# A mixture stage that runs each expert on its chosen 224 tokens instead of on all 1792

**Trace summary.** How to read it: one execution, slowest core, us unless ns; L and a number is a source line. 1 busy time by engine, 2 the same in 40 slices (tenths; PEclk the granted TensorE clock), 3 DMA queues, 4 the chain that set the end, 5 groups by cost and what they waited for, 6 DMA issues and landing times. The chain is left out here.

```text
span 1709.6 us, 45413 instructions
## 1 busy us (share of the span) xinstructions
PE 1470.5 (86%) x17550; PEld 1040.7 (61%) x17550; DVE 979.9 (57%) x2228; ACT 863.5 (51%) x1409; POOL 303.3 (18%) x346
## 2 busy tenths in 40 slices
PE   5985589999999999999999499978869766689997
PEld 3773146666666666666667377757736434558886
DVE  3553567777777777777764556655535333452213
ACT  1443146666666666666667522234427454543431
POOL 3212133332222233332220300012100000200000
PEclk9875589999999999999999699989979898599999
DMA  4003223333333333333320200073018995300000
GB/s 103 1 0 114 64 74 99 94 92 96 100 100 98 85 93 92 94 92 97 100 60 2 75 1 1 0 199 96 0 57 229 241 249 152 123 1 2 1 0 22
DMA packets 65813, 136.87 MB, mean 80 GB/s; under 512 B 29936, under 2 KB 39520, under 8 KB 64768
## 3 DMA queue, kind: packets, MB, share of 16 engines
q1 hardware_dynamic: 65664, 134.67, 28.6%
HBM read 89.44 MB, written 0.92 MB: 53 GB/s over the span
## 5 line engine op out<-in xcount | busy, mean ns | idle before, releaser
L883 DVE TENSOR_REDUCE c_thirds<-c_ring 112x1 f32<-112x500 f32 x768 | 481.1, 669 | 185.4 <-PE c_ring L760 184.8
L965 ACT ACTIVATE c_P<-c_psE 125x896 f32<-125x896 f32 x384 | 348.7, 921 | 150.6 <-PE c_psE L803 150.3
L760 PE MATMUL c_ring<-c_Kst,c_Qst 64*112 64x500 f16 x768 | 195.4, 407 | 44.7 <-DMA c_Qst<-c_zeros 14.9
L717 POOL TENSOR_TENSOR c_k_hi<-c_keys_f,c_one 128x500 f16<-128x500 f32 x96 | 97.9, 1020 | 510.2 <-ACT c_keys_f L940 409.8
L803 PEld LDWEIGHTS c_psE<-c_Qst,c_Kst 64*125 64x125 f16 x3072 | 121.4, 134 | 92.6 <-ACT c_P L965 59.9
L815 PE MATMUL c_psO<-c_P,c_V 125*32 125x168 f32 x3072 | 168.9, 313 | 0.0
L803 PE MATMUL c_psE<-c_Qst,c_Kst 64*125 64x112 f16 x3072 | 166.9, 228 | 1.0 <-ACT c_P L965 1.0
L760 PEld LDWEIGHTS c_ring<-c_Kst,c_Qst 64*112 64x112 f16 x768 | 70.8, 129 | 98.4 <-DVE c_thirds L883 46.8
L1640 ACT ACTIVATE m_hidden<-m_psH,m_b 128x448 f32<-128x448 f32 x128 | 74.9, 633 | 100.8 <-PE m_psH L1570 100.6
L751 PE MATMUL c_ring<-c_ctxT,c_wk 128*128 128x500 f32 x192 | 116.0, 690 | 6.6 <-DMA c_ctxT<-in_ctxT 5.6
L1579 PEld LDWEIGHTS m_psY<-m_w,m_hidden 128*112 128x112 f32 x1024 | 115.1, 177 | 3.5 <-issue 1.0
(11 more groups left out here) (275 smaller groups left out, 2343.5 us busy)
## 6 DMA issues: line engine op xcount, KB each, us to landing
c_ctxT<-in_ctxT SPq DMA_DIRECT2D x64, 750.0 KB, 21.5
c_Kst<-c_k_hi SPq DMA_DIRECT2D x256, 93.8 KB
c_rows<-in_ctx SPq DMA_DIRECT2D x32, 672.0 KB
c_Kst<-c_k_lo SPq DMA_DIRECT2D x128, 93.8 KB
c_Qst<-c_q_hi SPq DMA_DIRECT2D x256, 14.0 KB
c_mask<-in_mask SPq DMA_DIRECT2D x32, 82.0 KB
c_rows<-in_ctx SPq DMA_DIRECT2D x32, 78.0 KB
c_Qst<-c_q_lo SPq DMA_DIRECT2D x128, 14.0 KB
```

What stands on the lines that cost most here:

```text
L717: nc.gpsimd.tensor_tensor(k_hi[:, 1 - h, part], keys_f32[:, part], one[:].to_broadcast([128, THIRD]), ALU.mult).then_inc(k_hi_made, 1)
L760: nc.tensor.matmul(ring[units.bank(h, unit)][0:PT, 0:THIRD], Qst[v][strips[half], g, 2 * half:2 * half + 2, :], Kst[v][strips[half], g, TH ...
L883: nc.vector.tensor_reduce(thirds[:, tile, third:third + 1], bank[0:PT, 0:THIRD], AX.X, ALU.max).then_inc(read["max"], 1)
L965: nc.scalar.activation(P[:, c % P_SLOTS, :, :].rearrange("p g (a n) -> p a g n", a=2), psE[0:CHUNK, c % 2, :, 0:2 * GC].rearrange("p a (g ...
```

**Timings so far.**

| what | before |
|---|---|
| time, median of 3 runs (lowest to highest) | 1714.77 us (1712.7 to 1715.6) |
| the profiled execution: its own time, its span | 1711.73 us, 1709.6 us |
| TensorE busy in the span | 1470.5 us (86%) |
| VectorE busy in the span | 979.9 us (57%) |
| ScalarE busy in the span | 863.5 us (51%) |
| router of the last mixture stage, about | 1470 to 1482 us of the span |
| threshold rounds | 1485 to 1521 us |
| biases | 1524 to 1530 us |
| outputs and hidden products of all blocks | 1530 to 1697 us |
| last normalisation and store | 1697 to 1709.6 us |
| TensorE busy, granted clock, 1452 to 1517 us | 44.48 of 65 us, 0.71 |
| TensorE busy, granted clock, 1570 to 1610 us | 40.00 of 40 us, 1.00 |

**Reference program.**

```python
def _L1_ffn_ref(x, Ws, bs, W1, b1, W2, b2):
    N, E = B * S, Ws.shape[1]                 # 1792 tokens, 8 experts
    k = int(1.0 * N / E)                      # 224
    xf = x.reshape(N, D)                      # D = 128
    route_prob = jax.nn.softmax(xf @ Ws + bs, axis=-1).T
    route_vals, routes = jax.lax.top_k(route_prob, k)
    xin = xf[routes]
    h = jax.nn.gelu(jnp.einsum('ekd,edf->ekf', xin, W1) + b1[:, None, :])     # 512 hidden
    out = jnp.einsum('ekf,efd->ekd', h, W2) + b2[:, None, :]
    out = out * route_vals[..., None]
    final = jnp.zeros((N, D)).at[routes.reshape(-1)].add(out.reshape(-1, D))
    return final.reshape(B, S, D)
# then: x = _layernorm(x + _L1_ffn_ref(x, ...))
```

**Change tried.** Each expert gets its 224 tokens in dense form. A running count over `chosen` along a tile and a product with `before` across tiles give each chosen token its rank (1 to 224) within its expert, and 0 to the others. For an expert, VectorE compares the ranks with the numbers 1 to 224 to make 16 0/1 matrices `pick` (112 tokens x 224 places), and TensorE gathers by 16 products with the high and 16 with the low f16 part of `x`. Hidden layer and outputs run on 224 columns. The outputs are scaled by 16, split in a high part (ScalarE) and a low part (VectorE), and put back by 64 products of 128 columns with 0/1 matrices `place` (112 places x 1792 tokens, two halves), which VectorE makes from the ranks that the DMA wrote to DRAM and read back to all partitions. VectorE adds the result to `x` times the gate, as before. In the router, 16 bias products become one. The hidden products between the rounds are gone, and the rounds, the blocks and the experts are written out without loops.

```diff
+            def gather(e):
+                wait_pos(pe, x_moved, e)
+                for part, rows in enumerate((x_hi, x_lo)):
+                    for t in range(PAIRS):
+                        if part == 0 and t % 4 == 0:
+                            pe.wait_ge(pick_made, 4 * e + t // 4 + 1)
+                        mm = nc.tensor.matmul(psG[:, CHOICE * part:CHOICE * (part + 1)], rows[:, t, :],
+                                              pick[e % 2][:, t, :], start=(t == 0), stop=(t == PAIRS - 1))
+                mm.then_inc(g_ready, 1)
+            def hidden_of(e):
+                pe.wait_ge(x_moved, e + 1)
+                tokens = [chosen_x[e % 2][:, CHOICE * part:CHOICE * (part + 1)] for part in range(2)]
                 for c in range(FC):
+                    if c % 2 == 0:
+                        wait_pos(pe, gelu_made, FC * (e - 1) + c + 2)
+                    for part, (w, half) in enumerate(((w1_hi, 0), (w1_hi, 1), (w1_lo, 0))):
+                        mm = nc.tensor.matmul(psH[c // 2][:, CHOICE * (c % 2):CHOICE * (c % 2 + 1)], w[:, e, c, :],
+                                              tokens[half], start=(part == 0), stop=(part == 2))
...
+            def outputs(e):
+                pe.wait_ge(gelu_made, FC * (e + 1))
+                wait_pos(pe, lo_made, e)
+                for half in range(2):
                     for c in range(FC):
+                        mm = nc.tensor.matmul(psO[0:PT, 128 * half:128 * half + 128],
+                                              hidden[e % 2][:, c, SLOTS * half:SLOTS * (half + 1)], w2[:, e, c, :],
                                               start=(c == 0), stop=(c == FC - 1))
+                mm.then_inc(o_ready, 1)
...
+            def scatter(e):
+                pe.wait_ge(place_made, e + 1)
+                pe.wait_ge(lo_made, e + 1)
+                for k in range(4):
+                    at = 4 + 4 * e + k
+                    pe.wait_ge(y_added, at - 2)
+                    for t in range(4):
+                        tile = 4 * k + t
+                        for half in range(2):
+                            for part in range(2):
+                                mm = nc.tensor.matmul(psY[at % 3][0:PT, 128 * t:128 * t + 128],
+                                                      place[e % 2][:, half, PT * tile:PT * (tile + 1)],
+                                                      parts[e % 2][:, half, part, :],
+                                                      start=(half == 0 and part == 0), stop=(half == 1 and part == 1))
+                    mm.then_inc(y_ready, 1)
 
             core.wait_small(pe, "m1")
-            router_logits(core, pe, ws, psR, bs, logits_ready)
+            nc.tensor.matmul(psR[0:PT, 266:267], tri[0:PT, 0:PT], ones[:, 0:1], start=True, stop=True)
+            nc.tensor.matmul(psR[0:PT, 0:128].rearrange("p (t e) -> p t e", e=E), core.first_row[:, 0:PT],
+                             bs[:].unsqueeze(1).to_broadcast([128, PAIRS, E]), start=True, stop=False)
+            for t in range(PAIRS):
+                mm = nc.tensor.matmul(psR[0:PT, E * t:E * t + E], xT[:, PT * t:PT * (t + 1)], ws[:],
+                                      start=False, stop=(t == PAIRS - 1))
...
             for n in range(ROUNDS):
                 pe.wait_ge(counted, n + 1)
                 nc.tensor.matmul(psR[:, 256:256 + TRIALS], same[:], count[:], start=True, stop=True).then_inc(count_ready, 1)
-                if 1 <= n <= E:
-                    pe.wait_ge(w1_lo_made, n)
-                    hidden_of(0, n - 1)
...
+            pe.wait_ge(scanned, 1)
+            nc.tensor.matmul(psR[:, 267:268], before[:], marks[:, 1, PT - 1:PT], start=True, stop=True).then_inc(offset_ready, 1)
+            pe.wait_ge(rank_made, 1)
+            nc.tensor.transpose(psO[0:PT, 0:128], rank[:], core.ident[:]).then_inc(rank_ready, 1)
...
+            gather(0)
...
             for e in range(E):
+                if e + 1 < E:
+                    gather(e + 1)
+                hidden_of(e)
+                if e == 0:
+                    biases()
+                else:
+                    scatter(e - 1)
+                outputs(e)
+            scatter(E - 1)
...
+            def make_pick(e):
+                wait_pos(dve, g_ready, e - 1)
+                for t in range(PAIRS):
+                    made = vec.tensor_scalar(pick[e % 2][:, t, :], slots[:], rank_of[:, E * t + e:E * t + e + 1], None,
+                                             ALU.is_equal)
+                    if t % 4 == 3:
+                        made.then_inc(pick_made, 1)
+
+            def make_place(e):
+                dve.wait_ge(spread_out[e], 16)
+                wait_pos(dve, y_ready, 4 * e if e >= 2 else 0)
+                for half in range(2):
+                    made = vec.tensor_scalar(place[e % 2][:, half, :], spread[:, e, :], slot_of[:, half:half + 1], None,
+                                             ALU.is_equal)
+                made.then_inc(place_made, 1)
...
+            make_pick(0)
...
+            make_pick(1)
+            for e in range(E):
+                if e + 2 < E:
+                    make_pick(e + 2)
+                if e == 0:
+                    add_biases()
+                else:
+                    add_outputs(e - 1)
+                make_place(e)
+                dve.wait_ge(hi_made, e + 1)
+                vec.scalar_tensor_tensor(parts[e % 2][:, :, 1, :], psO[0:PT, 0:256].rearrange("p (h d) -> p h d", d=D),
+                                         OUT_SCALE, parts[e % 2][:, :, 0, :], ALU.mult,
+                                         ALU.subtract).then_inc(lo_made, 1)
...
+            add_outputs(E - 1)
```

More of the change, by code:

```diff
@@ L996, in chain, with router_logits @@
     return link, wait
-def router_logits(core, pe, w, bank, bias_row, ready):
+def router_logits(core, pe, w, bank, ready):
     nc = core.nc
     for t in range(PAIRS):
[L1003 to L1007, removed]
+        mm = nc.tensor.matmul(bank[0:PT, E * t:E * t + E], core.xT[:, PT * t:PT * (t + 1)], w[:], start=True, stop=True)
     mm.then_inc(ready, 1)
@@ L1088, in _ @@
             core.wait_small(pe, "m0")
-            router_logits(core, pe, wg, psR, None, logits_ready)
+            router_logits(core, pe, wg, psR, logits_ready)
             for n, (chosen, made) in enumerate(((first, first_made), (second, second_made))):
@@ L1502, in choosing_experts @@
     ROUNDS, TRIALS = BITS // AT_ONCE, 2 ** AT_ONCE - 1
+    SLOTS = CHOICE // 2
+    OUT_SCALE = 16.0
     core.measured = PAIRS - 4
@@ L1506, in choosing_experts @@
         ws, bs, b1 = (core.small[f"m1_{n}"] for n in ("ws", "bs", "b1"))
+        tri, ones = core.small["tri"], core.small["ones"]
         w1 = sb("m1_w1", [128, E, FC, 128])
         w1_hi, w1_lo = (sb(f"m1_w1_{n}", [128, E, FC, 128], F16) for n in ("hi", "lo"))
-        x_hi, x_lo = (sb(f"m1_x_{n}", [128, TOK], F16) for n in ("hi", "lo"))
+        x_hi, x_lo = (sb(f"m1_x_{n}", [PT, PAIRS, D], F16) for n in ("hi", "lo"))
         w2 = sb("m1_w2", [128, E, FC, D])
@@ L1526, in choosing_experts @@
         gates = sb("m1_gates", [PT, PAIRS, E])
-        hidden = sb("m1_hidden", [128, E, FC, BLK])
+        steps, steps_sum = (sb(f"m1_{n}", [PT, CHOICE]) for n in ("steps", "steps_sum"))
+        slots = sb("m1_slots", [PT, CHOICE], F16)
+        slot_of = sb("m1_slot_of", [PT, 2])
+        rank = sb("m1_rank", [128, PT])
+        rank16 = sb("m1_rank16", [128, PT], F16)
+        rank_of = sb("m1_rank_of", [PT, 128])
+        flat = nc.dram_tensor("m1_flat", (E, PAIRS, PT), F16, kind="Internal").ap()
+        spread = sb("m1_spread", [PT, E, TOK], F16)
+        pick = [sb(f"m1_pick{k}", [PT, PAIRS, CHOICE], F16) for k in range(2)]
+        place = [sb(f"m1_place{k}", [PT, 2, TOK], F16) for k in range(2)]
+        chosen_x = [sb(f"m1_chosen_x{k}", [128, 2 * CHOICE], F16) for k in range(2)]
+        hidden = [sb(f"m1_hidden{k}", [128, FC, CHOICE]) for k in range(2)]
+        parts = [sb(f"m1_parts{k}", [PT, 2, 2, D], F16) for k in range(2)]
         psR = ps("m1_psR", [128, 512])
-        psH = [ps(f"m1_psH{k}", [128, 512]) for k in range(4)]
-        psY = [ps(f"m1_psY{k}", [128, 512]) for k in range(2)]
+        psG = ps("m1_psG", [128, 512])
+        psH = [ps(f"m1_psH{k}", [128, 512]) for k in range(2)]
+        psO = ps("m1_psO", [128, 512])
+        psY = [ps(f"m1_psY{k}", [128, 512]) for k in range(3)]
         logits_ready, chained, shifted, exp_made, prob_made, pT_ready = (sem(f"m1_{n}") for n in (
@@ L1540, in choosing_experts @@
             "tried_made", "counted", "count_ready", "taken_made", "most_made", "prefix_made", "trial_made"))
-        asked, answered, gatesT_made, gates_ready, gates_made, b2_ready, b2_added = (sem(f"m1_{n}") for n in (
-            "asked", "answered", "gatesT_made", "gates_ready", "gates_made", "b2_ready", "b2_added"))
-        h_ready, gelu_made, y_ready, y_added = (sem(f"m1_{n}") for n in ("h_ready", "gelu_made", "y_ready", "y_added"))
```

(143 more changed lines are left out.)

**Estimate beforehand.** The prediction took TensorE to bound the last stage: experts start near 1526 and end at 1526 + 91 + 4 + 1 = 1622 against 1697, saving 75 us. That gave 1640 us, range 1618 to 1668.

**Outcome.** The kernel now needs 5.1% less time.

| what | before | after |
|---|---|---|
| time, median | 1715.18 us (4 runs, 1712.7 to 1719.69) | 1628.12 us (4 runs, 1623.67 to 1631.43) |
| ratio, 95% interval | | 0.9488 [0.9453, 0.9523] |
| span of the profiled execution | 1709.6 us | 1621.6 us |
| TensorE busy in the span | 1470.5 us | 1364.0 us |
| VectorE busy in the span | 979.9 us | 1016.6 us |

What follows compares the result with a forecast made beforehand.

Steps and rivals of the forecast that it cites:

- TensorE bounds the loop, before and after: Expert loop: TensorE works without a gap from 1530.3 to 1696.6 us, then costs 11.4 us per expert, 91 for eight.
- VectorE's new work, about 10 us for each expert, hides under TensorE: Expert loop: VectorE's additions, picks, places and output parts, 9.3 to 15.1 us per expert, taken as about 10, hidden.
- the high and low part of the outputs: Expert loop: VectorE's splitting of each expert's outputs into two f16 parts, put at 1.2 us.
- the strongest way to a slower kernel: Expert loop: VectorE (15 us) and TensorE (12 us) take turns over shared buffers, ending at 1757 us; slower given 0.02.
- Whether f16 goes faster than f32 on VectorE was left open: VectorE's 0/1 matrices: 0.16 to 0.35 us per pick instruction, 0.6 to 2.0 per place; no row showed f16's speed.
- A scatter product costs 0.085 us: Putting outputs back, 64 products per expert: between 0.054 and 0.10 us each, say 0.085, giving 5.4 us.
- Scan, rank, turn and first pick add 6.5 us ahead of the loop: Selection, before the first gather: the new ranking work and first pick add about 6.5 us.
- TensorE's slow start 3 us: Start of the experts: TensorE, nearly idle in the rounds, starts slowly, +3 us.
- The router's wait halves, -5.5 us: Ahead of the rounds: the router's wait of 12.04 us halves with the bias products gone, -5.5 us.
- The threshold rounds lose 2 us: Threshold rounds ahead of the experts: without a loop or hidden products they shorten by 2 us.
- A last addition of 1 us behind the loop: End of the stage: the closing 1 us in the sum 1526 + 91 + 4 + 1 = 1622.
- Two side sums: Old loop: 32 output and 24 hidden sets said to give 166 us; taking turns, 27 x 8 = 216, ending at 1757.

**Why the prediction was right in its direction and mechanism, and 12 us too high.**

The forecast was 1640 us with a range of 1618 to 1668; the measured 1628.12 us lies inside it. The main cause of the gain: TensorE, which worked without a gap in the expert loop, got half the work. Its loop shrank from 166.49 to 84.89 us, which is 81.6 of the 88.0 us between the two profiled spans. One expert costs it 9.58 us now (scatter 3.57, outputs 1.79, gather 3.07, hidden 1.15), where it cost four sets of outputs of 3.5 to 3.7 us each and three sets of hidden products of 2.3 us each in this loop, some 21 us. Two thirds of the new 9.58 us, 6.6 us, is the moving of tokens, and it still pays.

Step by step:

- *TensorE bounds the loop, before and after.* Right. Before, it was busy for 166.26 of 166.30 us, and VectorE's additions waited 128.0 us for it (the forecast read 91.7 us from a row that holds 96 of the 128 additions). After the change it was busy for 9.58 of a period of 9.58 us, and with 15 of the 32 gather products left out the period fell to between 8.15 and 8.66 us.
- *VectorE's new work, about 10 us for each expert, hides under TensorE.* Right, by less than a microsecond. VectorE's own period is 8.66 us: with the shorter gather it filled 8.66 us without a gap, and with each pick made twice 11.66 us. It came out below 10 us in part because the high and low part of the outputs, put at 1.2 us on VectorE, cost it 0.42 us: the high part is made on ScalarE. The period was the longer of the two engines' work in each of these kernels. If they took turns, as the strongest way to a slower kernel supposed, the two could not both be busy for 9.58 and 8.49 us of the same 9.58 us, as they are after the change; and picks made twice would have added 3.07 us to each period and not 2.1.
- *Whether f16 goes faster than f32 on VectorE was left open, with 0.16 to 0.35 us for a pick and 0.6 to 2.0 for a place.* The measured steps were 0.19 and 0.60 us, near the low ends. From the pick (271 ns, 224 columns) to the place (679 ns, 1792 columns) a column adds 0.26 ns, while the addition of 128 f32 columns alone takes 343 ns. In the Trainium skill, "VectorE: DVE Perf Modes", the section on the perf-mode tier table lists tensor_scalar on bf16 operands in SBUF at the 4x rate. At the 0.96 GHz that the page gives, that is 0.26 ns for a column, as an estimate, and the f16 operands measured here agree with it.
- *A scatter product costs 0.085 us, between its columns alone (0.054) and its weight load in full (0.098).* This is the term that was mis-sized, and the largest part of the miss. 64 products took 3.57 us, 0.056 each: the columns alone, within 0.002 us, with the load hidden. That is 1.8 us for each expert, about 15 us in all, against a forecast that came out 12 us too high. The load itself was even longer than assumed, 130 ns for 112 f16 columns against 99 to 102 ns for the 128 of the gather. In the Trainium skill, "TensorE: Matmul & The Clock Gate", the section on the weight-path perf modes says that the fast weight load wants 128 weights and a type other than FP32. The two load times agree with it in their order, and the step of 0.056 us shows that it made no difference here.
- *Scan, rank, turn and first pick add 6.5 us ahead of the loop, and TensorE's slow start 3 us.* Mis-sized. From the last threshold round to the first product behind the selection (biases before, gather after) took 3.18 us before and 6.36 after, so 3.2 more. The gather starts after four of the sixteen picks. The slow start came inside the loop: the first gather took 4.79 us at a mean granted clock of 0.66, a later one 3.06 at 1.00. The loop's start, put at 1526, came at 1521.
- *The router's wait halves, -5.5 us.* With the router's change alone in the kernel before, the wait fell from 12.09 to 6.54 us, 5.55 less. The profiled execution of the full change shows -7.14, as TensorE's clock was higher for a part of it (0.70 on the mean) and the same products took 4.46 instead of 6.01 us. That was luck of this execution: in three kernels with the same router they took 6.01 us.
- *The threshold rounds lose 2 us with the loop and the hidden products gone.* Wrong: 36.22 us became 36.04. The loop's 0.27 us before each late round went, but the wait for the small product that sums the counts rose from 0.48 to 0.69 us. Without the hidden products between the rounds TensorE was busy for 6.39 of 38.6 us here and the granted clock was 0.50, where it was busy for 24.69 of 39.0 us at 0.81 before. At the lower clock the records of the small product took 0.59 us instead of 0.39. A late round took 3.34 us before and 3.32 after. Two rows of VectorE's timeline, the last round before and after:

```profile
1520.47 0.17 DVE L1678 SCALAR_TENSOR_TENSOR m_taken<-m_psR,m_trial 128x7 int32<-128x7 f32 x1 [0.48 <-PE m_psR L1593]
```

```profile
1514.01 0.17 DVE L1769 SCALAR_TENSOR_TENSOR m_taken<-m_psR,m_trial 128x7 int32<-128x7 f32 x1 [0.69 <-PE m_psR L1665]
```

- *A last addition of 1 us behind the loop.* Mis-sized: the end behind TensorE's last product grew by 2.98 us. Every token's last addition now comes with the last expert, and the statistics for the normalisation behind it. After TensorE's last product VectorE has eight additions and twelve statistics to do, where it had four and four before.
- *Two side sums.* 32 sets of outputs at 3.72 us and 24 hidden sets at 2.3 make 174 us and not the 166 that the forecast names: 3.72 us is the length of the records, and from start to start a set takes 3.5. By the forecast's own terms, taking turns would end near 1765 us and not at 1757. Neither touches the 1640 us.

So the forecast put the loop's start 5 us and its last product 15 us too late (near 1621 against 1605.85), mostly from two terms that were put too high (scatter, first pick). The router, the rounds and the end were off by about 2 us each, in both directions.

**What to carry to other kernels.**

Where a dense loop is bound by TensorE, gathering and putting back by products with 0/1 matrices pays when the moving costs less than the computing that it spares: here 6.6 us of moves and 2.9 of computing for an expert replaced about 21 us of computing. Size the engine that makes the 0/1 matrices as carefully as TensorE: 8.66 us of VectorE under 9.58 of TensorE was free, and 3 us more on it lost 2.1 in each period. Once the two are that close, a shorter TensorE gains little (0.92 us of 1.44), so both have to be cut together.

**What the runs showed of the hardware that was not expected.**

- A product of 128 f16 columns with a fresh 112-column weight load of 130 ns goes at 0.056 us, 64 in a row, so a load that the trace records as longer than two products added at most 0.002 us to the 0.054 of the columns.
- In the kernel with each pick made twice and 15 of the 32 gather products left out, where TensorE waited 2.2 to 3.3 us for VectorE in each scatter, its granted clock fell in every second period (0.86 against 1.00 on the mean), and the same 16 output records took 3.3 us instead of 1.95. With the picks made twice alone and waits of 1.06 to 1.87 us it fell in one of four periods (0.87). With the 15 gather products left out alone, the clock rose one gather later than in the full change: the high part of the second gather took 3.15 us instead of 1.69. A TensorE that has just stopped being the bound can therefore slow down the chain that it still belongs to, though by little here: VectorE was idle for 0.92 us of four periods, 46.93 us, in the first of these kernels.
